# Mixes and routing arithmetic of a fused RWKV and mixture-of-experts kernel moved from VectorE to ScalarE and GpSimd

## The chip, the cores and the metric

The kernel runs on one core of a Trainium2 chip. The metric is the time of one execution on the device in microseconds (us). The engines are TensorE (PE; its weight loads are PEld), VectorE (DVE), ScalarE (ACT), GpSimd (POOL) and SyncE (SP, which here only issues DMAs). Each engine works through its own instructions in order and waits for semaphores that other engines raise.

## What is computed

The input x has 2 sequences of 4096 tokens and 256 channels. A time-mix layer is followed by a layer norm, a mixture of 32 experts (each token goes to its best two) and a second layer norm.

```python
xx = shift(x) - x                                  # the token before, minus this one
m = tanh((x + xx * maa_x) @ maa_w1)                # 4 groups of 32
mw, mk, mv, mr = (m[f] @ maa_w2[f] for f in range(4))
xw, xk, xv, xr = (x + xx * (maa_f + m_f))          # "the mixes", one for each of w, k, v, r
r, k, v = xr @ W_r, xk @ W_k, xv @ W_v             # 16 heads of 16
w = exp(-exp(decay + tanh(xw @ decay_w1) @ decay_w2))
S_t = w_t * S_(t-1) + k_t v_t                      # the scan, along 4096 tokens
y_t = r_t (S_(t-1) + u k_t v_t)
x1 = layernorm(x + layernorm(y; ln_g, ln_b) @ W_o)
logits = x1 @ gate_w + gate_b; top two experts, weights = softmax over the two
pos = running count of the expert's tokens; a token past CAP slots is dropped
out = layernorm(x1 + sum over the two of weight * (gelu(x1 @ w1 + b1) @ w2 + b2))
```

## The kernel before

The program has three blocks: `time_mix` (the scan, the norm and the routing), `experts` and `last_norm`. The change touches `time_mix` alone.

`time_mix` works in 16 chunks of 512 tokens. Channels lie on partitions, in NH = 2 halves of 128. Three things are in work at a time, in one **body**: chunk i is scanned, chunk i+1 is prepared (`stage_a`: mixes, r, k, v and w) and chunk i-1 is finished (`stage_c`: norms, W_o, gate, routing, scatter of its rows to the experts' slots). Bodies 0 to 15 follow a preamble that prepares chunk 0, and a tail that finishes chunk 15.

A body has 16 **pairs** p = 0 to 15, each of two of the 32 scans of a chunk. For a pair TensorE spreads v over the partitions into two PSUM banks (`spread_v`, L563, one pair ahead: pair p+1's spread may start when the scans of pair p-1 are done), VectorE multiplies these by k (L813) and scans them (L820). After every second pair GpSimd multiplies the four scanned states by r (`multiply`, L1040; the eight products of a body are called product 0 to 7), and TensorE sums them (L573). The ring of states has room for four such groups.

Between the pairs stand slots: pair p holds slots 2p and 2p+1, and the tables `AT` and `C_AT` say at which slot a step of `stage_a` or `stage_c` stands on every engine. The steps that matter here:

- `x0`, `x1` (slots 0, 1): TensorE turns the tokens, ScalarE copies them to `xT`. VectorE then subtracts (`xx`, L673, slot 2).
- `hid` (slot 2): ScalarE's tanh and high part; VectorE computes the low part at slot 5 (L687), which the third matmul of the first mix waits for.
- `mw0`, `mw1`, `mk0`, `mk1`, `mv0`, `mv1` (slots 5 to 10) and `mr0`, `mr1` (18, 19): TensorE puts m into one of two PSUM banks `pa`. One slot later VectorE computes (m + maa) * xx into `xm` (L682, which frees the bank) and GpSimd adds x (L1026).
- `dw` (11), `K0`, `K1` (12, 13), `V0`, `V1` (15, 16), `R0`, `R1` (23, 24): matmuls of the mixes; K0 waits for four finished mixes, V0 for six, R0 for eight. TensorE runs them in this order among the spreads: K0, the sum of product 1, K1, then the spread of pair 8.
- V's high part is kept by ScalarE, its low part comes from VectorE three slots later (L693); SP then stacks both by DMA for the next chunk's spreads.
- `norm1` (11), `norm2` (23): ScalarE's root, VectorE's reciprocal and offset (L708, L710), ScalarE's scaling.
- `top` (28), `count` (30), `place` (30): VectorE finds the best two experts, TensorE counts, VectorE computes position, weights and slot in thirteen small instructions (L774 to L799). `scatter` (31, behind the body's last pair): GpSimd issues eight indirect DMAs (L1053) behind product 7.

SP also fills the experts' slots with zeros at the start; those DMAs are issued behind the stacking of chunk 0's v, and the stacking for chunk 1 queues behind them.

## Time and profile before

| | us |
|---|---|
| median of 3 runs (2510.86 to 2529.39) | 2528.02 |
| the profiled execution | 2527.71 |
| its span | 2526.0 |

Busy shares of the span: PE 78%, DVE 77%, POOL 51%, ACT 39%. The time mix takes the first 1515 us or so, the experts and the last norm the rest. In the rows below a name has lost its digits (`vb<-vb,kT` is L813), "x2" means two such instructions, and a bracket tells how long the engine sat idle before and for whom. A body's end means the end of its last scan.

### The profile page before, as it was taken

To read this page: it belongs to the slowest core of one execution; us is meant where nothing else is said; L and a number is where in the kernel's file an instruction comes from. 1 tells how busy PE (TensorE), PEld (TensorE's weight loads), DVE (VectorE), ACT (ScalarE), POOL (GpSimd) and SP (SyncE) were. 2 spreads that over 40 slices of the span, in tenths; PEclk is the share of its full clock that TensorE was granted. 3 is DMA by queue.
4 is the path that set the end of the run, shared out by engine and by line. 5 is a ranking of instruction groups with operands and counts; after the bars stand their busy time and mean duration, and the time that the engine had idled before them with its cause. 6 is when DMAs were issued, how large, how long until landed. Compare 5 with 4: busy or idle time off the path is not lost. (4 is left out here: it accounts for less than half of the span.)

```text
span 2526.0 us, 34986 instructions
## 1 busy us (share of the span) xinstructions
PE 1981.6 (78%) x11174; PEld 1428.1 (57%) x11174; DVE 1948.0 (77%) x3236; ACT 980.7 (39%) x1663; POOL 1282.2 (51%) x762
## 2 busy tenths in 40 slices
PE   5737767867686777677777538999999999999990
PEld 2213333433333333333333228999999999999990
DVE  3949999999999999999999925665666665666645
ACT  2113323322342333333233225545555445555445
POOL 3625656566565556665666432444444444434440
PEclk9968988888898888889888658999999999999995
DMA  3951112111110111121112014544554545544438
GB/s 86 231 119 49 28 42 59 26 36 57 52 31 32 56 25 47 39 55 25 39 35 63 9 36 131 121 117 116 134 125 112 122 114 119 141 115 119 116 61 270
DMA packets 172520, 208.98 MB, mean 83 GB/s; under 512 B 12476, under 2 KB 152160, under 8 KB 172448
## 3 DMA queue, kind: packets, MB, share of 16 engines
q1 hardware_dynamic: 133200, 164.29, 23.5%
q0 software_dynamic: 28672, 34.78, 8.0%
q10 hardware_dynamic: 10576, 9.13, 1.1%
q8 instruction: 23, 0.38, 0.1%
q14 instruction: 49, 0.40, 0.0%
HBM read 118.65 MB, written 75.53 MB: 77 GB/s over the span
## 5 line engine op out<-in xcount | busy, mean ns | idle before, releaser
L1040 POOL TENSOR_TENSOR prod<-S,rT 128x2048 f32<-128x2048 f32 x128 | 536.3, 4191 | 315.1 <-DVE S L820 314.9
L820 DVE TENSOR_TENSOR_SCAN S<-wT,S,vb 128x512 f32<-128x512 f32 x512 | 624.7, 1261 | 0.0
L1238 PE MATMUL up<-x_parts,w_parts 128*128 128x308 f32 x3072 | 464.6, 308 | 1.5 <-DVE x_parts L1349 1.5
L1254 PE MATMUL down<-w_parts,h_parts 128*128 128x256 f32 (+1 forms) x3840 | 464.4, 282 | 0.0
L1254 PEld LDWEIGHTS down<-w_parts,h_parts 128*128 128x128 f32 (+1 forms) x3840 | 458.9, 184 | 2.6
L1238 PEld LDWEIGHTS up<-x_parts,w_parts 128*128 128x128 f32 x3072 | 439.8, 189 | 2.1 <-issue 1.8
L563 PE MATMUL vb<-v_stack,pick_v 128*128 128x512 f32 x512 | 218.7, 513 | 255.9 <-DVE S L820 218.4
L1311 POOL TENSOR_TENSOR ye<-ye,weight 128x256 f32<-128x256 f32 (+1 forms) x160 | 205.8, 1286 | 376.8 <-DVE ye L1401 376.8
L1392 DVE TENSOR_TENSOR h_parts<-h_full,h_parts 128x616 fp32r<-128x616 f32 x256 | 212.5, 830 | 200.8 <-ACT h_parts L1289 200.5
L1289 ACT ACTIVATE h_full<-up,b_now 128x616 f32<-128x616 f32 x256 | 198.7, 776 | 427.9 <-PE up L1238 427.0
L1319 POOL DMA_INDIRECT sums<-ye,sum_at x160 | 280.7, 1754 | 151.1 <-POOL ye L1311 139.1
L813 DVE TENSOR_TENSOR vb<-vb,kT 128x512 f32<-128x512 f32 x512 | 327.6, 685 | 32.5 <-PE vb L563 31.6
L563 PEld LDWEIGHTS vb<-v_stack,pick_v 128*128 128x128 f32 x512 | 93.5, 215 | 360.0 <-DVE S L820 286.2
L1026 POOL TENSOR_TENSOR xm<-xm,xT 128x512 f32<-128x512 f32 x128 | 144.8, 1139 | 233.9 <-DVE xm L682 233.9
L1289 ACT ACTIVATE h_parts<-up,b_now 128x616 fp32r<-128x616 f32 x256 | 196.5, 768 | 0.0
L1401 DVE TENSOR_TENSOR ye<-down,b_sb 128x256 f32<-128x256 f32 (+1 forms) x160 | 68.0, 425 | 161.9 <-PE down L1254 160.5
L1053 POOL DMA_INDIRECT expert_in_rows<-x_row,put_slot x128 | 133.5, 1043 | 93.2 <-DVE put_slot L799 54.4
L573 PE MATMUL ypsum<-prod,sum_y 128*32 128x512 f32 x1024 | 157.6, 691 | 22.8 <-ACT y_sum L945 16.6
L470 PE MATMUL pa<-hid_parts,maa_w_sb 128*128 128x512 f32 x384 | 130.3, 451 | 28.5 <-DVE hid_parts L687 25.1
L470 PEld LDWEIGHTS pa<-hid_parts,maa_w_sb 128*128 128x128 f32 x384 | 71.0, 199 | 79.6 <-DVE hid_parts L687 31.6
L682 DVE SCALAR_TENSOR_TENSOR xm<-pa,mu,xx 128x512 f32<-128x512 f32 x128 | 92.5, 734 | 12.2 <-PE pa L470 12.1
L939 ACT ACTIVATE carry<-S 128x4 f32<-128x4 f32 x128 | 26.0, 203 | 191.9 <-DVE S L820 191.9
(169 smaller groups left out, 2510.6 us busy)
## 6 DMA issues: line engine op xcount, KB each, us to landing
w_raw<-in_L_ffn_w_dram SPq DMA_DIRECT2D x64, 1024.0 KB, 8.8
expert_in_rows<-y_tok SPq DMA_DIRECT2D x10, 1957.5 KB, 27.9
xe<-expert_in_rows SPq DMA_DIRECT2D x32, 522.0 KB
v_stack<-v_parts SPq DMA_DIRECT2D x64, 256.0 KB, 4.5
x_tok<-in_L_attn_x_dram SPq DMA_DIRECT2D x16, 512.0 KB, 4.2
x_res<-in_L_attn_x_dram SPq DMA_DIRECT2D x16, 512.0 KB, 3.5
...
```

The source lines that it names most:

```text
L470: last = pe.matmul(pa_of(f"m{n}{h}"), w2_sb[:, wp, f, h * P:(h + 1) * P], hid_parts[:, hp, :], start=k == 0, stop=k == 2)
L563: pe.matmul(vb[:, p % 2, g, :], pick_v[:, j % JG, :], v_stack[:, par, half, j // JG, :], start=True, stop=True).then_inc(vb_full, 1)
L573: last = pe.matmul(ypsum[32 * g:32 * g + 32, :], sum_y[:, jj, :], prod[:, q % 2, g, :], start=jj == 0, stop=False)
L813: dve.tensor_tensor(vb[:, p % 2, g, :], vb[:, p % 2, g, :], kT[:, par, half, :], ALU.mult).then_inc(kv_done, 1)
L820: dve.tensor_tensor_scan(line[:, 1:TC + 1], wT[:, par, half, :], vb[:, p % 2, g, :], line[:, 0:1], ALU.mult, ALU.add).then_inc(scanned, 1)
L1040: pool.tensor_tensor(prod[:, q % 2], S[:, q % RING, :, 0:TC], rT[:, par, half, None, :].to_broadcast([P, QUAD, TC]), ALU.mult).then_inc(pr ...
L1238: last = pe.matmul(up[:, f % 2, half, 0:HC], w1_parts[:, par, wp, k, f * P:(f + 1) * P], x_parts[:, par, xp, k, half * HC:(half + 1) * HC] ...
L1254: last = pe.matmul(down[0:m, (par * TILES + t) % 2, 0:C], h_parts[:, hp, f, t * P:t * P + m], w2_parts[:, par, wp, f, :], start=(f, n) == ...
L1289: act.activation(out.rearrange("p (a b) -> p a b", a=2), up[:, f % 2, :, 0:HC], ACT.Gelu, bias=b1_now[:, par, f:f + 1]).then_inc(gelu_done, 1)
L1311: pool.tensor_tensor(ye[0:m, par, t, :], ye[0:m, par, t, :], weight[0:m, par, t:t + 1].to_broadcast([m, C]), ALU.mult).then_inc(y_weighed, 1)
L1319: pool.indirect_dma_start(out=sums[:, :], out_offset=bass.IndirectOffsetOnAxis(ap=sum_at[0:m, par, t:t + 1], axis=0), in_=ye[0:m, par, t, ...
L1392: dve.tensor_tensor(h_parts[:, 1, f, :], h_full[:, f % 2, :], h_parts[:, 0, f, :].bitcast(F32), ALU.subtract).then_inc(h_low, 1)
```

## The change

- **The mixes** in three steps: ScalarE adds maa while it copies m from PSUM to `xm` (at the slot of the matmul itself), GpSimd multiplies by `xx` and then adds x, with a wait for itself between. `xx` is computed on GpSimd.
- **Low parts**: tanh writes back into PSUM, `hid`'s and V's low parts read PSUM instead of an SBUF copy, and their PSUM banks are freed by VectorE's low part, so one step later.
- **Offsets** of both norms on ScalarE, as -mean and four one-column multiplications each.
- **Expert weights** on ScalarE: a tanh of half the gap and two scalings replace exp, sum, reciprocal and product.
- **Counts, slots and places** on GpSimd: eight small instructions ahead of the scatter.

```diff
@@ SP @@
-                sp.wait_ge(v_low, stage_value(i, NH, NH))
+                wait_drained(sp, i, "V0")
+                wait_drained(sp, i, "V1")
@@ TensorE @@
-                                if f == 0 and h == 0 and k != 1:
-                                    pe.wait_ge(hid_split, stage_value(i, 2, 1 + hp))
+                                if f == 0 and h == 0 and k == 0:
+                                    pe.wait_ge(hid_split, stage_value(i, 1, 1))
+                                if f == 0 and h == 0 and k == 2:
+                                    wait_drained(pe, i, "hid")
@@ VectorE @@
-                    dve.tensor_tensor(xx[:], xT[:, :, 0:TC], xT[:, :, 1:TC + 1], ALU.subtract).then_inc(xx_done, 1)
...
-                            dve.scalar_tensor_tensor(xm[:, XM_OF[n], h, :], pa_of(f"m{n}{h}"), mu[:, f, h:h + 1],
-                                                     xx[:, h, :], ALU.add, ALU.mult
-                                                     ).then_inc(drained_sem(f"m{n}{h}"), 1)
...
-                    dve.tensor_tensor(hid_parts[:, 1, :], hid[:], hid_parts[:, 0, :].bitcast(F32), ALU.subtract
-                                      ).then_inc(hid_split, 1)
+                    dve.tensor_tensor(hid_parts[:, 1, :], pa_of("hid"), hid_parts[:, 0, :].bitcast(F32), ALU.subtract
+                                      ).then_inc(drained_sem("hid"), 1)
...
-                        dve.tensor_tensor(v_parts[:, 1, h, :], v_full[:, h, :], v_parts[:, 0, h, :].bitcast(F32),
-                                          ALU.subtract).then_inc(v_low, 1)
+                        dve.tensor_tensor(v_parts[:, 1, h, :], pa_of(f"V{h}"), v_parts[:, 0, h, :].bitcast(F32),
+                                          ALU.subtract).then_inc(drained_sem(f"V{h}"), 1)
...
-                dve.scalar_tensor_tensor(offset[:, which, :], mv[:, which, :, 0], -1.0, rstd[:, which, :],
-                                         ALU.mult, ALU.mult).then_inc(s_dve, 1)
@@ ScalarE @@
-                    act.activation(hid[:], pa_of("hid"), ACT.Tanh).then_inc(drained_sem("hid"), 1)
+                    act.activation(pa_of("hid"), pa_of("hid"), ACT.Tanh).then_inc(hid_set, 1)
...
+                        if s == AT[f"m{n}{h}"]:
+                            drain(i, f"m{n}{h}")
+                            if n == "r":
+                                act.wait_ge(a_full, stage_value(i, NA, FA["dw"] + 1))
+                            act.activation(xm[:, XM_OF[n], h, :], pa_of(f"m{n}{h}"), ACT.Identity,
+                                           bias=mu[:, f, h:h + 1]).then_inc(drained_sem(f"m{n}{h}"), 1)
...
+                        for t in range(TPC):
+                            act.activation(offset[:, which, t:t + 1], minus_mean[:, which, t:t + 1], ACT.Copy,
+                                           scale=rstd[:, which, t:t + 1]).then_inc(offset_set, 1)
...
-                    act.activation(ratio[:], gap[:], ACT.Exp).then_inc(ratio_done, 1)
+                    act.activation(ratio[:], gap[:], ACT.Tanh, scale=0.5).then_inc(tanh_done, 1)
+                    act.wait_ge(tanh_done, stage_value(i, 1, 1))
+                    for c, sign in enumerate((-0.5, 0.5)):
+                        act.activation(row_weights[:, :, c], ratio[:], ACT.Identity, bias=half_col[:, 0:1], scale=sign
+                                       ).then_inc(weights_set, 1)
@@ GpSimd @@
+                if s == AT["x1"] + 1:
+                    wait_drained(pool, i, "x0")
+                    wait_drained(pool, i, "x1")
+                    pool.wait_ge(x_moved, stage_value(i, 1, 1))
+                    wait_from(pool, a_full, stage_value(i, NA, 0))
+                    pool.tensor_tensor(xx[:], xT[:, :, 0:TC], xT[:, :, 1:TC + 1], ALU.subtract).then_inc(xx_done, 1)
+                    pool.wait_ge(xx_done, stage_value(i, 1, 1))
...
                             m = xm[:, XM_OF[n], h, :]
+                            pool.tensor_tensor(m, m, xx[:, h, :], ALU.mult).then_inc(weighed, 1)
+                            pool.wait_ge(weighed, stage_value(i, MIX * NH, f * NH + h + 1))
                             pool.tensor_tensor(m, m, xT[:, h, 1:TC + 1], ALU.add).then_inc(mixed, 1)
...
-                    pool.wait_ge(s_dve, stage_value(i, NCH, PUT_AT))
+                    pool.wait_ge(fresh_set, stage_value(i, 1, 1))
+                    pool.tensor_tensor(seen[:], seen[:], fresh[:], ALU.add).then_inc(seen_set, 1)
+                    pool.wait_ge(c_drained, stage_value(i, NCF, 10))
...
+                    pool.tensor_copy(put_slot[:], slot_f[:]).then_inc(placed, 1)
+                    pool.wait_ge(weights_set, stage_value(i, 2, 2))
+                    pool.wait_ge(placed, stage_value(i, NPLACE, NPLACE))
+                    pool.wait_ge(row_moved, stage_value(i, 1, 1))
```

On GpSimd, this is what stands in the kernel before from the last products of a body to product 3 of the next one's (L1040 are the products, L1053 the scatter, L1026 the adds of the mixes):

```order
L1040 TENSOR_TENSOR prod<-S,rT 128x2048 [waits reduced,scanned] x2
L1053 DMA expert_in_rows<-x_row,put_slot 19680x261 [waits s_dve,s_fill]
L1053 DMA expert_in_rows<-x_row,put_slot 19680x261 x7
L1040 TENSOR_TENSOR prod<-S,rT 128x2048 [waits reduced,scanned]
L1026 TENSOR_TENSOR xm<-xm,xT 128x512 [waits a_drained1]
L1026 TENSOR_TENSOR xm<-xm,xT 128x512 [waits a_drained0]
L1040 TENSOR_TENSOR prod<-S,rT 128x2048 [waits reduced,scanned]
L1026 TENSOR_TENSOR xm<-xm,xT 128x512 [waits a_drained1]
L1026 TENSOR_TENSOR xm<-xm,xT 128x512 [waits a_drained0]
L1026 TENSOR_TENSOR xm<-xm,xT 128x512 [waits a_drained1]
L1026 TENSOR_TENSOR xm<-xm,xT 128x512 [waits a_drained0]
L1040 TENSOR_TENSOR prod<-S,rT 128x2048 [waits reduced,scanned] x2
```

The mixes here are single adds, and product 0 stands right behind the scatter.

In the changed kernel the same place begins with the products (here L1045) and goes on with the small instructions that were VectorE's:

```order
L1045 TENSOR_TENSOR prod<-S,rT 128x2048 [waits reduced,scanned] x2
L1053 TENSOR_TENSOR seen<-seen,fresh 128x32 [waits fresh_set]
L1057 TENSOR_SCALAR past<-pos 128x8 [waits c_drained]
L1059 TENSOR_SCALAR slot_f<-x_row 128x8
L1060 COPY x_row<-sum_row 128x4
L1062 TENSOR_TENSOR past<-past,pos 128x8 [waits placed]
L1063 TENSOR_SCALAR sum_row<-sum_row 128x4
L1065 TENSOR_TENSOR slot_f<-slot_f,past 128x8 [waits placed]
L1069 CAST put_slot<-slot_f 128x8 [waits placed]
```

These eight have moved here, with three waits of GpSimd for itself among them.

Behind the scatter (L1078) `xx` now stands ahead of product 0, and every mix has two instructions (L1029, L1031):

```order
L1078 DMA expert_in_rows<-x_row,put_slot 19680x261 x7
L1022 TENSOR_TENSOR xx<-xT 128x1024 [waits x_moved,a_full,a_drained1,a_drained0]
L1045 TENSOR_TENSOR prod<-S,rT 128x2048 [waits reduced,scanned,xx_done]
L1029 TENSOR_TENSOR xm<-xm,xx 128x512 [waits a_drained1]
L1031 TENSOR_TENSOR xm<-xm,xT 128x512 [waits weighed]
L1029 TENSOR_TENSOR xm<-xm,xx 128x512 [waits a_drained0]
L1031 TENSOR_TENSOR xm<-xm,xT 128x512 [waits weighed]
L1045 TENSOR_TENSOR prod<-S,rT 128x2048 [waits reduced,scanned]
L1029 TENSOR_TENSOR xm<-xm,xx 128x512 [waits a_drained1]
L1031 TENSOR_TENSOR xm<-xm,xT 128x512 [waits weighed]
L1029 TENSOR_TENSOR xm<-xm,xx 128x512 [waits a_drained0]
L1031 TENSOR_TENSOR xm<-xm,xT 128x512 [waits weighed]
```

So between product 7 and K's mixes GpSimd has eight small instructions, `xx` and four multiplications more than before. On VectorE, this is what stands before behind the last scans of a body (fresh, position, seen, weights, slot, then u times v, L698, and the jump of the loop):

```order
L776 TENSOR_REDUCE fresh<-hits 128x32
L778 TENSOR_REDUCE pos<-scratch 128x8 [waits s_dve]
L779 TENSOR_TENSOR seen<-seen,fresh 128x32
L782 TENSOR_SCALAR one_more<-ratio 128x4 [waits ratio_done]
L784 RECIPROCAL x_row<-one_more 128x4 [waits s_dve]
L787 TENSOR_SCALAR past<-pos 128x8 [waits c_drained]
L789 SCALAR_TENSOR_TENSOR slot_f<-x_row,pos 128x8
L792 TENSOR_TENSOR x_row<-x_row,ratio 128x4 [waits s_dve]
L795 COPY x_row<-sum_row 128x4
L796 TENSOR_SCALAR sum_row<-sum_row 128x4
L799 TENSOR_TENSOR put_slot<-slot_f,past 128x8 [waits s_dve,scattered]
L698 TENSOR_TENSOR uT<-pa,v_full 128x512 [waits a_full]
```

And in the changed kernel, from the last pair on:

```order
L790 TENSOR_TENSOR vb<-vb,kT 128x512 [waits vb_full] x2
L797 SCALAR_TENSOR_TENSOR S<-wT,S,vb 128x512 [waits kv_done] x2
L770 TENSOR_TENSOR scratch<-pc,onehot 128x128 [waits c_full]
L770 TENSOR_TENSOR scratch<-pc,onehot 128x128
L773 TENSOR_REDUCE fresh<-hits 128x32 [waits seen_set]
L777 TENSOR_REDUCE pos<-scratch 128x8 [waits placed,s_dve]
L697 TENSOR_TENSOR uT<-pa,v_full 128x512 [waits a_full]
L425 UNCONDITIONAL_BRANCH
```

Nine small instructions have left VectorE here, and the two reductions that stay have new waits: for `seen` of the chunk before, and for the places of the chunk before.

## Rows read from the trace of the kernel before

**Rows 1.** Windows of the time mix: busy us by engine, PEclk, DMA share, GB/s.

```profile
600.00:700.00 100.00, 71.96 (x266) 34.41 (x270) 95.82 (x147) 30.48 (x63) 64.80 (x35) 0.85 0.18 53
680.00:684.00 4.00, 3.74 (x14) 1.58 (x14) 3.97 (x6) 0.51 (x2) 3.64 (x1) 0.50 0.30 90
```

**Rows 2.** DVE by line, 0 to 1640 us: busy us, mean ns, idle before.

```profile
L682 DVE SCALAR_TENSOR_TENSOR xm<-pa,mu,xx 128x512 f32<-128x512 f32 x128 | 92.5, 734 | 12.2 <-PE pa L470 12.1
...
L779 DVE TENSOR_TENSOR seen<-seen,fresh 128x32 bf16<-128x32 bf16 x16 | 50.2, 3138 | 0.0
...
L710 DVE SCALAR_TENSOR_TENSOR offset<-mv,rstd 128x4 f32<-128x4 f32 x32 | 40.9, 1278 | 1.1
...
L687 DVE TENSOR_TENSOR hid_parts<-hid,hid_parts 128x512 fp32r<-128x512 f32 x16 | 39.4, 2464 | 6.9 <-ACT hid_parts L863 6.8
...
L693 DVE TENSOR_TENSOR v_parts<-v_full,v_parts 128x512 fp32r<-128x512 f32 x32 | 32.8, 1024 | 7.9 <-ACT v_full L878 7.9
...
L673 DVE TENSOR_TENSOR xx<-xT 128x1024 f32<-128x1024 f32 x16 | 19.3, 1203 | 4.1 <-ACT xT L857 4.1
```

**Rows 3.** Single lines of DVE: duration min/median/max in ns.

```profile
L779 DVE TENSOR_TENSOR seen<-seen,fresh x16: 183/3354/3355, 242.5 to 1500.8; 128x32 bf16<-128x32 bf16 x16
...
L813 DVE TENSOR_TENSOR vb<-vb,kT x512: 666/686/700, 59.1 to 1449.5; 128x512 f32<-128x512 f32 x171
...
L710 DVE SCALAR_TENSOR_TENSOR offset<-mv,rstd x32: 161/844/4170, 191.0 to 1486.4; 128x4 f32<-128x4 f32 x32
```

**Rows 4.** Timeline of DVE: start us, us; last scan pair of bodies 1 and 14.

```profile
239.00 2.44 DVE L820 TENSOR_TENSOR_SCAN S<-wT,S,vb 128x512 f32<-128x512 f32 x2
...
1370.10 2.44 DVE L820 TENSOR_TENSOR_SCAN S<-wT,S,vb 128x512 f32<-128x512 f32 x2
```

**Rows 5.** Timeline of DVE in one body: pair 8, then what follows the last scans.

```profile
641.60 1.26 DVE L813 TENSOR_TENSOR vb<-vb,kT 128x512 f32<-128x512 f32 x2
...
680.12 0.46 DVE L774 TENSOR_TENSOR scratch<-pc,onehot 128x128 f32<-128x128 f32 x2
...
685.14 0.16 DVE L799 TENSOR_TENSOR put_slot<-slot_f,past 128x8 uint32<-128x8 f32 x1
```

**Rows 6.** Timeline of GpSimd (POOL): last product of that body, first and last scatter issue.

```profile
680.36 4.18 POOL L1040 TENSOR_TENSOR prod<-S,rT 128x2048 f32<-128x2048 f32 x1 [6.34 <-DVE S L820]
...
686.18 1.01 POOL L1053 DMA_INDIRECT expert_in_rows<-x_row,put_slot  x1 [1.64 <-DVE put_slot L799]
...
695.67 0.98 POOL L1053 DMA_INDIRECT expert_in_rows<-x_row,put_slot  x1 [0.31 <-issue]
```

**Rows 7.** Lines of GpSimd: ns min/median/max; last row: busy us, mean ns.

```profile
L1026 POOL TENSOR_TENSOR xm<-xm,xT x128: 1081/1092/1473, 34.5 to 1349.4; 128x512 f32<-128x512 f32 x128
...
L1031 POOL TENSOR_TENSOR xx<-rT,kT x32: 1260/1278/1295, 54.2 to 1360.2; 128x512 f32<-128x512 f32 x32
...
L1311 POOL TENSOR_TENSOR ye<-ye,weight x160: 614/1173/1722, 1550.3 to 2461.6; 128x256 f32<-128x256 f32 x128, 112x256 f32<-112x256 f32 x32
...
L1015 POOL IOTA expert_id<- 128x32 f32 x1 | 0.2, 163 | 0.1
```

**Rows 8.** Timeline of TensorE: K0 there, spread of pair 8, wo0, spread after idling.

```profile
633.52 1.98 PE L486 MATMUL pa<-xm,wk_sb 128*128 128x512 f32 x4
...
638.19 0.73 PE L563 MATMUL vb<-v_stack,pick_v 128*128 128x512 f32 x2
...
645.10 1.99 PE L526 MATMUL pc<-wo_sb,yT 128*128 128x256 f32 x8
...
680.26 1.22 PE L563 MATMUL vb<-v_stack,pick_v 128*128 128x512 f32 x2 [3.64 <-DVE S L820]
```

**Rows 9.** Timeline of GpSimd in the preamble: its six mixes of chunk 0.

```profile
34.52 6.34 POOL L1026 TENSOR_TENSOR xm<-xm,xT 128x512 f32<-128x512 f32 x6 [22.91 <-DVE xm L682]
```

**Rows 10.** Timeline of DVE: end of chunk 0 preparation, and the first pair of body 1.

```profile
48.71 0.68 DVE L693 TENSOR_TENSOR v_parts<-v_full,v_parts 128x512 fp32r<-128x512 f32 x1
...
159.07 1.30 DVE L813 TENSOR_TENSOR vb<-vb,kT 128x512 f32<-128x512 f32 x2 [31.61 <-PE vb L563]
```

More of the change, by code:

```diff
@@ L167, in time_mix @@
         xm = sb("xm", [P, 3, NH, TC])
-        hid = sb("hid", [P, TC])
+        e_raw = sb("e_raw", [P, TC])
         hid_parts = sb("hid_parts", [P, 2, TC], F32R)
@@ L256, in time_mix @@
         normed = sem("normed")
-        ratio_done = sem("ratio_done")
+        tanh_done = sem("tanh_done")
+        weights_set = sem("weights_set")
+        placed = sem("placed")
+        row_moved = sem("row_moved")
         scattered = sem("scattered")
@@ L859, in stage_a @@
                     drain(i, "hid")
-                    act.activation(hid[:], pa_of("hid"), ACT.Tanh).then_inc(drained_sem("hid"), 1)
-                    wait_drained(act, i, "hid")
-                    act.activation(hid_parts[:, 0, :], hid[:], ACT.Copy).then_inc(hid_split, 1)
+                    act.activation(pa_of("hid"), pa_of("hid"), ACT.Tanh).then_inc(hid_set, 1)
+                    act.wait_ge(hid_set, stage_value(i, 1, 1))
+                    act.activation(hid_parts[:, 0, :], pa_of("hid"), ACT.Copy).then_inc(hid_split, 1)
+                for f, n in enumerate(MIXES):
+                    for h in range(NH):
+                        if s == AT[f"m{n}{h}"]:
[4 more added lines that the diff above has]
+                                           bias=mu[:, f, h:h + 1]).then_inc(drained_sem(f"m{n}{h}"), 1)
                 if s == AT["dw"]:
```

96 lines of the change are left out of this document (48 added, 48 removed).

## The prediction, made before the changed kernel had run

> **What bounds the kernel now.** I read the windows of the whole span first, to see which engine is full and where. In the time mix VectorE is busy 95.8 of 100 us, TensorE 72.0, GpSimd 64.8 and ScalarE 30.5 [rows 1]; after about 1515 us TensorE is full, and no instruction there changes. So the change is decided in the time mix, and there VectorE sets the end. Bodies 2 to 14 are the steady part: the last scans of body 1 end at 239.00 + 2.44 = 241.4, those of body 14 at 1372.5 [rows 4], so thirteen bodies take 87.0 us each. Next I read VectorE's lines and the spread of their durations, to see what the moved instructions cost and why, and last the timelines of GpSimd and TensorE, to see who comes second.
>
> One thing in the durations explains much. `seen` adds 32 columns in 3.35 us as a rule, and in 0.18 at best; the offset, four columns, takes 0.16 to 4.17. The multiplication by k, 512 columns with one input in PSUM, never leaves 0.67 to 0.70 [rows 3]. The slow ones read two SBUF tiles, and a product on GpSimd takes 4.18 [rows 6]: such an instruction waits until GpSimd's runs out.
>
> **What leaves VectorE, per body.** Eight mixes of 0.73, of which about 0.66 counts since starts overlap: 5.3, and 0.7 of waiting for TensorE before the first. `xx` 1.2. `seen` 3.2. Two offsets 2.5. The rest of the weights and places: from the last scans to put_slot's end pass 5.2 (680.12 to 685.30) [rows 5]; without `seen`, and without the two products (0.46) and two reductions that stay, taken at 1.2 together, 0.8. `hid`'s low part falls from 2.46 to about the 0.69 of the multiplication by k, if an input in PSUM spares it the wait: 1.8; V's first one likewise 0.7 (mean 1.02 of two) [rows 2, 3]. Sum 16.2; VectorE alone would need about 71 us per body. One microsecond comes back, because without `xx` it reaches `hid`'s low part before ScalarE has the high part.
>
> ScalarE gets eight copies, ten short instructions per body for the norms and two for the weights, some 8 us on 30.5 % busy [rows 1]. That lies beside other work; if it did not, the mixes would reach GpSimd later, but GpSimd is later still (below).
>
> **What GpSimd gets, and where that lies.** An add of 512 columns takes 1.09, the multiplication r by k of the same size 1.28 [rows 7]. I take 1.28 for the new multiplication (the nearest row in kind), 0.1 for the wait between, 1.09 for the add: 2.45 a mix instead of 1.09. `xx`, 1024 columns, 2.2. The trace has no small arithmetic on GpSimd. Below is nothing; the nearest rows are an iota of 32 columns, 0.16, and a multiplication of 256 columns by one broadcast column, median 1.17 [rows 7]. I take 0.16, the nearer in size, so 1.3 for eight, 0.3 for three waits, and the 0.9 that lie between put_slot's end and the first issue [rows 5, 6]: 2.5.
>
 By the rule four multiplications ahead of K0 would be 0.8 shorter, and the time 11 us less.
>
> Now the walk, from a body's last scans (0):
>
> - Product 7 runs to 4.4 (it starts 0.24 behind the scans and takes 4.18), the small instructions to 6.9, the eight scatter issues 10.5 (686.18 to 696.65) [rows 5, 6], so to 17.4. Before, they ended at 16.5.
> - `xx` to 19.6, product 0 to 23.8, mw0 and mw1 to 28.7, product 1 to 32.9, mk0 and mk1 to 37.8.
> - K0 on TensorE waits for these four mixes, and behind K0 stand a sum, K1 and the spread of pair 8. From K0's start to that spread took 633.52 to about 638.7, 5.2 [rows 8]. TensorE will have waited some six us before. In the trace, after an idle 3.64 a spread took 1.22 where it takes 0.73 otherwise [rows 8], in a stretch whose granted clock was 0.50, the lower of the two levels (1.2 GHz) [rows 1]. So I let K0's 1.98 grow by 1.3: pair 8 can start at 44.3.
> - VectorE has its pairs 0 to 7 done long before: 3 until pair 0, eight pairs of 3.55, `hid` 1.8, statistics 2.1, so 35.5; even its wait for the root of norm1, which stands behind dw on ScalarE, ends by 33 and lies in this slack. It waits some 7 us.
> - From pair 8 to the last scans took 641.60 to 680.12, 38.5 [rows 5]. Two mixes (1.3), one blocked low part (0.7) and an offset (0.1) go: 36.4. W_o's first product ended 13.6 behind K0's start (645.10 + 1.99) [rows 8], now at 52.7; VectorE wants it at about 52.0 and waits 0.7. The body ends at 44.3 + 36.4 + 0.7 = 81.4.
> - A second way round: mr0 comes to GpSimd at about 55, then product 4, mr1 and R0, so that TensorE's gate product ends near 75 and the body near 82.
>
> I take 82.0 per body: 5.0 less than 87.0, not 16. Where the stall goes: the scans no longer wait for VectorE, they wait for GpSimd's in-order queue by way of K0, and the scatter and `xx` stand in that queue ahead of the mixes.
>
> **The other stretches.** The preamble has no other work to hide GpSimd: six mixes took 6.3, ending at 40.9 [rows 9], and V's low parts ended at 49.4 [rows 10]. Now they take 14.7 and V starts when they end; between nothing and the 8.4 of their growth I take +5, since TensorE was still at K0 when they ended. It counts, because SP issues the zero filling behind V's stacking and body 1 starts when these DMAs let the next stacking through (159.07 after 31.6 of waiting) [rows 10]. Body 1 has no scatter ahead of it, VectorE bounds it: -12. Body 15 prepares no chunk: `seen` 3.2, two offsets of 1.3 to 4.2 [rows 2, 3], the places 0.8: -10. The tail gets four column operations per norm and the small instructions of GpSimd on its path: +2.
>
> **Sum.** Span 2526.0 + 5 - 12 - 13 x 5.0 - 10 + 2 = 2446; the profiled execution adds 1.7 around its span, so 2447.7, and since it stood 0.3 from the median I predict 2447.
>
> **The rivals.**
>
> *GpSimd keeps up, VectorE stays the bound.* For it: 64.8 busy now, about 70 of 82 then, so the queue is not full on average. Against it: the order in that queue and K0's wait. It would need pair 8 to start some 8 us earlier. Gain 15 per body: 2447 - 13 x 10 = 2317.
>
> *GpSimd's small instructions are dear* (slower than before). At the median 1.17 of the broadcast multiplication, eight are 8.1 longer than taken, all on the chain: a body takes 90, the time is 2447 + 105 = 2552. It decides from 0.94 each (6.2 per body eat up the gain). At the largest row, 1.72, it would be 2609. Against it: that multiplication has 256 columns, runs beside other VectorE work, and its shortest is 0.61.
>
> *VectorE is blocked behind the later products.* Product 6 runs until about 75 by the second way, and the instructions of `top` (74 to 77) read two SBUF tiles (the equality and the hits); before, GpSimd stood idle there. Blocked for the whole of a product they lose up to 4.2 per body, on the path: 2447 + 54 = 2501. The page SBUF — State Buffer of the Trainium skill (section Who interferes with whom) says of these: a VectorE instruction with two SBUF inputs contends with a GpSimd one that reads SBUF, and the later one is blocked to the end. The trace agrees (3.35 against 0.18 for `seen`). Perfetto Trace Analysis (section Optimizing Scalar/DVE Operations) warns for that reason that moving work between the two might not help; for VectorE's scans and multiplications by k the trace gives no sign of that, since they read PSUM.
>
> *The change does nothing for the blocked low parts* (PSUM or not). Then `hid`'s low part stays at up to 3.7; the mixes on GpSimd start only at 23.8, so this is hidden, and the time stays 2447.
>
> **How the numbers follow.** The walk 0.57 (2400 to 2490: a body of 78.5 to 85.5); VectorE bounds or nearly so 0.15 (below 2400); blocked at `top` 0.14 (2490 to 2510); dear instructions 0.14 (2510 to 2610). About 1% (25 us) is what a measurement of this kernel can tell from no change, so faster means under 2503: the walk, the first rival and half of the third, 0.78. Within 1%: the rest of the third and the nearer half of the dear case, 0.14. Slower: 0.08. The range leaves out 0.09 at either end: 2340 to 2530.
>
> **What would show it.** In the changed profile: VectorE's lines lose the long `seen` and offset, and `hid`'s low part stays near 0.7; VectorE idles some 7 us per body, on one multiplication by k, behind TensorE's spread of pair 8, and TensorE before it on GpSimd's add of mk1 at K0; GpSimd is busy near 85 of 100 us between 300 and 1300; eight small GpSimd instructions take about 2.5 with the first issue; bodies end 82 apart. It is wrong if VectorE stays above 95 of 100 (first rival), or if the time from product 7's end to the first issue is over 6 us (second), or if the equality in `top` takes over 1 us (third).

## The result, and the profile after

The changed kernel takes 2439.2 us (median; 2438.4 to 2441.6), the kernel before, on the same chip, 2522.0 (2510.9 to 2529.4). The ratio is 0.968, 95% interval 0.963 to 0.972: faster by 3.2%. Predicted was 2447. The profiled execution has a span of 2439.8 us against 2526.0.

First the windows of the time mix (busy us by engine, then PEclk, DMA share, GB/s), to be read beside [rows 1].

```profile
600.00:700.00 100.00, 77.48 (x303) 37.66 (x303) 82.51 (x128) 42.53 (x95) 80.74 (x51) 0.87 0.13 37
680.00:684.00 4.00, 0.00 (x0) 0.00 (x0) 4.00 (x6) 2.85 (x9) 3.84 (x5) 0.52 0.01 2
```

No engine is full any more. VectorE fell from 95.8 to 82.5 of 100 us, and GpSimd rose from 64.8 to 80.7. Between 680 and 684 TensorE does nothing at all, and its granted clock falls to 0.52, about its lower level (1.2 GHz).

VectorE's lines from 240 to 1290 us (busy us, mean ns, then the idle time ahead of them and its releaser), to be read beside [rows 2].

```profile
L790 DVE TENSOR_TENSOR vb<-vb,kT 128x512 f32<-128x512 f32 x410 | 262.5, 686 | 54.3 <-PE vb L577 53.3 <-issue 0.9
...
L692 DVE TENSOR_TENSOR v_parts<-pa,v_parts 128x512 fp32r<-128x512 f32 x26 | 17.8, 686 | 0.1
...
L686 DVE TENSOR_TENSOR hid_parts<-pa,hid_parts 128x512 fp32r<-128x512 f32 x13 | 8.8, 676 | 5.6 <-ACT hid_parts L840 5.6
...
L761 DVE TENSOR_TENSOR onehot<-expert_id,x_row 128x128 f32<-128x128 f32 x24 | 5.9, 288 | 0.4
```

The low parts that now read PSUM are short: 0.68 for `hid` where it was 2.46, 0.69 for V where it was 1.02 (low_from_sbuf below shows that PSUM is the cause for V only). The multiplication by k waits 53.3 us for TensorE's spreads, 4.1 on average in each of 13 bodies: that wait is new.

Now one body on GpSimd (start us, us), from the last product of body 6 on, beside [rows 6]. VectorE goes on behind the last scans at 646.50.

```profile
646.66 4.19 POOL L1045 TENSOR_TENSOR prod<-S,rT 128x2048 f32<-128x2048 f32 x1 [6.51 <-DVE S L797]
650.80 0.24 POOL L1053 TENSOR_TENSOR seen<-seen,fresh 128x32 bf16<-128x32 bf16 x1
...
652.68 0.19 POOL L1069 CAST put_slot<-slot_f 128x8 uint32<-128x8 f32 x1 [0.17 <-POOL slot_f L1065]
653.79 1.07 POOL L1078 DMA_INDIRECT expert_in_rows<-x_row,put_slot  x1 [0.92 <-POOL put_slot L1069]
...
662.85 0.97 POOL L1078 DMA_INDIRECT expert_in_rows<-x_row,put_slot  x1 [0.30 <-issue]
663.84 1.91 POOL L1022 TENSOR_TENSOR xx<-xT 128x1024 f32<-128x1024 f32 x1
666.02 4.26 POOL L1045 TENSOR_TENSOR prod<-S,rT 128x2048 f32<-128x2048 f32 x1 [0.27 <-POOL xx L1022]
...
675.05 4.17 POOL L1045 TENSOR_TENSOR prod<-S,rT 128x2048 f32<-128x2048 f32 x1
...
682.91 1.09 POOL L1031 TENSOR_TENSOR xm<-xm,xT 128x512 f32<-128x512 f32 x1
```

The same body on TensorE (K0, the spread of pair 8 behind K1, R0), beside [rows 8], and on VectorE, beside [rows 5].

```profile
684.06 3.41 PE L499 MATMUL pa<-xm,wk_sb 128*128 128x512 f32 x4 [6.31 <-POOL xm L1031]
...
689.82 1.03 PE L577 MATMUL vb<-v_stack,pick_v 128*128 128x512 f32 x2
...
709.60 1.98 PE L499 MATMUL pa<-xm,wr_sb 128*128 128x512 f32 x4 [1.45 <-POOL xm L1031]
```

```profile
679.35 0.18 DVE L707 RECIPROCAL rstd<-rstd 128x4 f32<-128x4 f32 x1 [3.80 <-ACT rstd L899]
690.65 1.30 DVE L790 TENSOR_TENSOR vb<-vb,kT 128x512 f32<-128x512 f32 x2 [4.02 <-PE vb L577]
```

GpSimd's last mix of k ends at 684.00, K0 starts at 684.06 after TensorE has idled 6.31 us, and takes 3.41 where it took 1.98; pair 8 starts at 690.65. VectorE waits twice on the way, 3.80 us for norm 1's root (behind dw on ScalarE, dw behind the mixes of w) and 4.02 for the spread: 7.8 us in this body. This is one of the five bodies between 2 and 14 in which VectorE also loses 2.2 us at the loop's turn and 1.0 ahead of `hid`'s low part. In the other eight it comes to the root that much earlier and, as a rule, waits some 7.3 us for it:

```profile
597.28 0.18 DVE L707 RECIPROCAL rstd<-rstd 128x4 f32<-128x4 f32 x1 [7.35 <-ACT rstd L899]
```

The root's row starts 32.6 to 32.9 us behind the last scans in all thirteen, pair 8 at 44.0 to 44.6. On average VectorE waits 6.0 for the root and 4.1 for the spread: 10.1 us per body.

### The profile page after: what moved, and what is told of

Same layout as the page of the kernel before. It is cut to its first block and busy times, and to the rows that moved or that the text cites. A ratio compares the mean times of both kernels' runs of the same rounds, so it can differ in the third digit from the quotient of the medians.

```text
span 2439.8 us, 35469 instructions
## 1 busy us (share of the span) xinstructions
PE 1939.1 (79%) x11174; PEld 1413.2 (58%) x11174; DVE 1714.3 (70%) x2917; ACT 1101.0 (45%) x1983; POOL 1493.3 (61%) x1034
## 5 line engine op out<-in xcount | busy, mean ns | idle before, releaser
L1045 POOL TENSOR_TENSOR prod<-S,rT 128x2048 f32<-128x2048 f32 x128 | 535.4, 4189 | 128.6 <-DVE S L797 125.5
L587 PE MATMUL ypsum<-prod,sum_y 128*32 128x512 f32 x1024 | 163.7, 717 | 93.3 <-POOL prod L1045 63.5
L1029 POOL TENSOR_TENSOR xm<-xm,xx 128x512 f32<-128x512 f32 x128 | 163.1, 1274 | 67.1 <-ACT xm L847 67.1
L847 ACT ACTIVATE xm<-pa,mu 128x512 f32<-128x512 f32 x128 | 88.1, 688 | 186.9 <-PE pa L483 185.3
L499 PE MATMUL pa<-xm,wk_sb 128*128 128x512 f32 x128 | 86.3, 813 | 91.7 <-POOL xm L1031 91.7
L1078 POOL DMA_INDIRECT expert_in_rows<-x_row,put_slot x128 | 126.7, 990 | 51.8 <-issue 38.0
L1031 POOL TENSOR_TENSOR xm<-xm,xT 128x512 f32<-128x512 f32 x128 | 139.7, 1092 | 10.0
```

The costliest lines, as they stand in the source:

```text
L587: last = pe.matmul(ypsum[32 * g:32 * g + 32, :], sum_y[:, jj, :], prod[:, q % 2, g, :], start=jj == 0, stop=False)
L1029: pool.tensor_tensor(m, m, xx[:, h, :], ALU.mult).then_inc(weighed, 1)
L1045: pool.tensor_tensor(prod[:, q % 2], S[:, q % RING, :, 0:TC], rT[:, par, half, None, :].to_broadcast([P, QUAD, TC]), ALU.mult).then_inc(pr ...
```

## The experiments

All kernels but `mixes_only` start from the changed one. Times are medians; each kernel was compared with runs of the kernel before in its own batch (medians 2520 to 2527), and the ratio is to those. "To pair 8" goes from the end of a body's last scans to the first scan of pair 8 of the next body, "to the end" from there to its last scans; body, and these two, are read from the traces, the body as the mean of bodies 2 to 14, the two parts as typical values. The width of the intervals comes mostly from the kernel before (2510 to 2540), and the batches ran on different chips, so a small difference between two changed kernels is read from their bodies too.

| kernel | us | ratio, 95% interval | body | to pair 8 | to the end |
|---|---|---|---|---|---|
| before | 2520 to 2527 | 1 | 87.0 | 47.6 to 52.4 | 37.4 |
| changed | 2439.2 | 0.963 to 0.972 | 82.0 | 45.3 | 36.7 |
| mixes_only | 2504.4 | 0.989 to 0.994 | 85.3 | 44.4, 46.1 | 42.2, 38.0 |
| mixes_back | 2417.7 | 0.951 to 0.964 | 79.7 | 40.1 to 42.5 | 37.5 to 39.6 |
| mixes_half | 2376.5 | 0.934 to 0.947 | 76.9 | 38.8 to 41.3 | 35.9 to 37.8 |
| extra_ahead | 2491.4 | 0.982 to 0.990 | 85.3 | 48.7 | 36.7 |
| extra_behind | 2466.6 | 0.973 to 0.981 | 83.7 | 45.3, 46.4 | 37.9 |
| low_from_sbuf | 2490.9 | 0.982 to 0.990 | 85.5 | 46.4 | 38.7 |
| prod1_late | 2439.3 | 0.959 to 0.972 | 81.7 | 43.6 | 38.4 |
| warm_k0 | 2443.6 | 0.963 to 0.971 | 81.9 | 43.8, 45.5 | 37.9, 36.6 |
| prod4_late | 2453.1 | 0.967 to 0.977 | 82.5 | 45.3 to 46.8 | 36.7 |
| prod1_4_late | 2416.4 | 0.953 to 0.963 | 79.9 | 41.9, 43.6 | 36.6, 37.8 |
| mixes_w | 2397.6 | 0.946 to 0.955 | 78.4 | 41.7 | 36.8 |
| mixes_w_1_4_late | 2372.1 | 0.939 to 0.944 | 76.6 | 40.6 | 36.0 to 36.5 |

### What the mixes bring, alone and with the rest

**mixes_back**: everything of the change but the mixes (the edit is shortened).

```diff
 VectorE:  + dve.tensor_tensor(xx[:], xT[:, :, 0:TC], xT[:, :, 1:TC + 1], ALU.subtract)
           + dve.scalar_tensor_tensor(xm[:, XM_OF[n], h, :], pa_of(f"m{n}{h}"), mu[:, f, h:h + 1],
           +                          xx[:, h, :], ALU.add, ALU.mult)
 ScalarE:  - act.activation(xm[...], pa_of(f"m{n}{h}"), ACT.Identity, bias=mu[:, f, h:h + 1])
 GpSimd:   - pool.tensor_tensor(xx[:], ...)   - pool.tensor_tensor(m, m, xx[:, h, :], ALU.mult)
```

> The changed kernel with the mixes and xx as before (VectorE drains and multiplies, GpSimd only adds); all other parts of the change stay. Theory (K0 waits for GpSimd's in-order queue): VectorE takes back 5.3 + 0.7 for the mixes and 1.2 for xx, GpSimd's queue ahead of K0 loses xx (1.9) and four multiplications (5.4), so VectorE bounds the body again at about 71 + 7 = 78 us instead of 82.0; 13 bodies give 52 back, the preamble 4: about 2385 us, faster than the changed kernel. Rival (what VectorE is relieved of is what counts, and the mixes are nearly half of it): giving 7 of 16 us back lengthens a body, 2475 us or more, slower than the changed kernel.

Measured 2417.7, 21 us faster than the changed kernel: the move of the mixes, taken by itself out of this kernel, costs time. The bodies, 79.7 against 82.0, say the same. VectorE no longer waits for pair 8 and is busy 74.8 us of a body; it sets the end again. Its need can be worked out: in the changed kernel a body is 82.0 with 10.1 of waiting, so 71.9 of its own; eight mixes of 0.66 and `xx` 1.2 come on top, the 0.4 that it waits on average ahead of `hid`'s low part goes: 78.0, as I had expected. The bodies take 1.7 more because VectorE waits 2.0 for TensorE's m ahead of the mixes, where I had counted 0.7. That is 22 of the 33 us by which my 2385 was too low; the rest lies outside these bodies: body 1 is 3 us longer, what follows body 15 is 3.5 longer, and the 4 of the preamble did not come back.

**mixes_only**: the kernel before with the mixes and `xx` moved, and nothing else.

> The kernel before with the mixes and xx alone moved to ScalarE and GpSimd; counts, slots, places, weights, offsets and low parts stay on VectorE as before. Theory: the queue is the changed kernel's, less about 1.2 us since VectorE makes the slots beside product 7; a body takes 81 to 84, and with nothing spared in body 15 the time is about 2460 us. So the mixes alone bring some 65 us, the rest alone (other run) some 140, both together 85. Rival (the parts add up): mixes 45 and the rest 40, so about 2480 here and 2485 in the other run.

Measured 2504.4, a body of 85.3: 1.7 won instead of the 3 to 6 that I expected, and above the 2480 of the rival. The lines of VectorE from 240 to 1290 us show one half of the cause:

```profile
L678 DVE TENSOR_TENSOR v_parts<-v_full,v_parts 128x512 fp32r<-128x512 f32 x24 | 46.7, 1947 | 0.3 <-issue 0.3
L764 DVE TENSOR_TENSOR seen<-seen,fresh 128x32 bf16<-128x32 bf16 x13 | 43.1, 3312 | 0.0
L695 DVE SCALAR_TENSOR_TENSOR offset<-mv,rstd 128x4 f32<-128x4 f32 x24 | 37.8, 1576 | 0.8
```

V's low parts take 1.95 on average and the offset 1.58 (1.05 and 1.09 before, in the same stretch), `seen` still 3.31: with GpSimd fuller, these instructions of VectorE, which read two SBUF tiles, lose 2.8 us more per body. The other half is the wait for the spread of pair 8, which is new here too: 2.6 us per body on average. So 1.7 for the mixes alone, 7.3 for the rest alone (87.0 - 79.7), and 5.0 together: the parts don't add.

**mixes_half**: as mixes_back, for the mixes of w and k only (and `xx`); those of v and r stay on ScalarE and GpSimd.

> The changed kernel with xx and the mixes of w and k as before on VectorE; those of v and r drained on ScalarE and finished on GpSimd. Theory: the queue ahead of K0 is 1.9 + 5.4 us shorter, so pair 8 no longer waits; VectorE has 71 + 1.2 + 2.7 + the wait for hid, about 75.5 to 77 a body, 2439 - 13 x 6 = about 2360 us. Rival (TensorE, busy 63 us a body with its waits for V and R, takes over as the bound): a body stays at 79 or more, 2400 us.

Measured 2376.5, 63 us below the changed kernel. By the same count VectorE needs 71.9 + 4 x 0.66 + 1.2 - 0.4 = 75.3, and it waits 0.7 ahead of its mixes and 0.8 for norm 1's root, together 76.8; the bodies take 76.9, and GpSimd's queue ahead of K0 is short enough to stay out of the way. The windows of mixes_back and of mixes_half, 600 to 700 us:

```profile
600.00:700.00 100.00, 78.58 (x305) 38.44 (x305) 92.96 (x151) 39.11 (x89) 62.71 (x39) 0.90 0.17 48
```

```profile
600.00:700.00 100.00, 78.38 (x325) 37.94 (x325) 93.32 (x160) 45.17 (x104) 72.71 (x46) 0.89 0.14 43
```

In both VectorE is busy 93 of 100 us; the second gets some 4% further through its bodies in that time (76.9 us each instead of 79.7).

### Is it GpSimd's queue ahead of K0?

**extra_ahead** and **extra_behind**: two additions of 512 columns on GpSimd per body, into a tile that nothing else needs, ahead of `xx`, or behind product 6. (The edit is shortened; in both GpSimd also waits once, at its start, for the weights to be loaded.)

```diff
+for k in range(2):
+    pool.tensor_tensor(spare_out[:], wr_sb[:], wk_sb[:], ALU.add)      # ahead: just before xx; behind: slot 28
```

> The changed kernel with two more GpSimd additions per body, 512 columns each (2.2 to 2.6 us together), of two weight tiles into an unused tile, ahead of xx (between the scatter and product 0). Theory: they stand in the queue that K0 waits for, so every one of the 14 steady bodies takes 2.2 to 2.6 longer: 2439 + 33 = about 2472 us. Rival (VectorE's waits have another cause): no change.

> The same two additions per body at another place of GpSimd's queue, behind product 6 (slot 28), where GpSimd idles 6.5 us until the last scans. Theory: they are free, 2439 us, save up to 1.3 a body (18 us) if VectorE's equality or hits, which read two SBUF tiles, fall behind one of them. Rival (GpSimd's total of 80 busy us in 100 is the bound): as dear as ahead of xx, 2472 us.

Ahead, the two took 2.70 us, and every body 3.3 more: K0 and pair 8 moved with them, and K0 slowed from 3.41 to 3.78, although TensorE had idled no longer ahead of it.

```profile
682.15 2.70 POOL L1022 TENSOR_TENSOR spare_out<-wr_sb,wk_sb 128x512 f32<-128x512 f32 x2
```

```profile
704.98 3.78 PE L501 MATMUL pa<-xm,wk_sb 128*128 128x512 f32 x4 [6.32 <-POOL xm L1037]
```

Behind, where GpSimd idles over 6 us per body, the same work still cost 1.7 us a body. It is not the queue that pays, but VectorE: 1.2 of the 1.7 fall behind pair 8. GpSimd's row, then VectorE's at that moment:

```profile
733.45 2.69 POOL L1037 TENSOR_TENSOR spare_out<-wr_sb,wk_sb 128x512 f32<-128x512 f32 x2
```

```profile
735.02 1.47 DVE L763 TENSOR_TENSOR onehot<-expert_id,x_row 128x128 f32<-128x128 f32 x2
```

The two equality comparisons (`onehot`, two SBUF inputs) take 1.47 where they take 0.49 otherwise, and are over just after the second addition has ended (736.49 against 736.14). The gap of the two best, ahead of them, takes 0.42 instead of 0.14 behind the first addition; the two make up the 1.2. So a microsecond ahead of K0 costs its full length or more, one in GpSimd's idle time about two thirds.

### Why shorter ways to K0 brought nothing

**prod1_late**: product 1 goes behind the mixes of k.

```diff
-                    if p % 2 == 1:
+                    if p % 2 == 1 and p != 3:
                         multiply(i, par, p // 2)
+                    if p == 4:
+                        multiply(i, par, 1)
```

> The changed kernel with one thing moved in GpSimd's queue: product 1 stands behind the mixes of k instead of ahead of them. No work is added or taken away. Theory: K0 is released 4.2 us earlier, the sum of product 1 and K1 behind it then wait for product 1 instead; pair 8 starts 3 us earlier, a body takes 79, the time is about 2400 us. Rival (the sum of GpSimd's work, not its order, is what bounds): no change, 2439 us.

Measured 2439.3: nothing won. Pair 8 did start earlier, by 1.7 us (43.6 instead of 45.3), not by the 3 that were expected, and the 1.7 was lost again behind pair 8 (38.4 instead of 36.7). Both losses go with TensorE's clock. One body escaped them: in body 3 K0, the sum, K1 and R0 took 1.98, 1.07, 1.98 and 1.99, pair 8 came at 41.8, and the body took 79.6, close to the 79 expected. In bodies 4 to 14 the sum takes 1.9 and K1 2.7 to 2.9 (granted clock 1.00 from 354 to 358 us in body 3, 0.50 from 762 to 766 in body 8). K1 in body 3:

```profile
356.96 1.98 PE L499 MATMUL pa<-xm,wk_sb 128*128 128x512 f32 x4
```

TensorE (K0, the sum, R0) and VectorE in body 8:

```profile
759.45 2.95 PE L499 MATMUL pa<-xm,wk_sb 128*128 128x512 f32 x4 [2.19 <-POOL xm L1031]
763.58 1.94 PE L587 MATMUL ypsum<-prod,sum_y 128*32 128x512 f32 x8 [1.18 <-POOL prod L1045]
...
787.50 3.68 PE L499 MATMUL pa<-xm,wr_sb 128*128 128x512 f32 x4 [1.46 <-POOL xm L1031]
```

```profile
768.53 1.30 DVE L790 TENSOR_TENSOR vb<-vb,kT 128x512 f32<-128x512 f32 x2 [2.37 <-PE vb L577]
...
797.28 1.30 DVE L790 TENSOR_TENSOR vb<-vb,kT 128x512 f32<-128x512 f32 x2 [1.52 <-PE vb L577]
```

R0 takes 3.68 where it took 1.98 in the changed kernel, and VectorE waits 1.52 for the spread of pair 14 behind it. The granted clock differs there (changed kernel, then prod1_late, a stretch with R0 in each):

```profile
710.00:715.00 5.00, 3.76 (x10) 1.51 (x8) 4.40 (x7) 3.92 (x12) 5.00 (x2) 1.00 0.00 0
```

```profile
705.00:710.00 5.00, 4.42 (x8) 2.01 (x9) 4.16 (x6) 2.26 (x5) 4.62 (x2) 0.66 0.00 0
```

**warm_k0**: five more products into K0's PSUM tile ahead of K0, overwritten by K0, so that TensorE doesn't idle before it.

```diff
+for _ in range(5):
+    pe.matmul(pa_of("K0"), w_sb[:, 0, 0:P], xT[:, 0, 1:TC + 1], start=True, stop=True)
```

> The changed kernel with five more matmuls of 512 columns (about 0.5 us each pass, 4.9 us together) on TensorE just ahead of its wait for the mixes of K0, into the bank that K0 then overwrites; their result is unused. They fill most of the 6.3 us that TensorE idles. Theory: K0 took 3.48 us behind that idle time where it took 1.98 before, in a stretch whose granted clock fell to about the lower level; with TensorE busy until shortly before it, it takes 2.0, a body 1.4 less, the time 2439 - 19 = 2420 us. Rival (K0 is slow for another reason, or the added matmuls come late): no change or a few us more.

Measured 2443.6, no gain, by a like exchange. TensorE's rows of one body (K0, a sum of products, the spread of pair 14), VectorE's pair 14, and the window around it:

```profile
605.06 1.98 PE L502 MATMUL pa<-xm,wk_sb 128*128 128x512 f32 x4 [2.04 <-POOL xm L1034]
...
635.36 1.78 PE L590 MATMUL ypsum<-prod,sum_y 128*32 128x512 f32 x8 [2.00 <-ACT y_sum L944]
...
637.84 1.20 PE L580 MATMUL vb<-v_stack,pick_v 128*128 128x512 f32 x2
```

```profile
638.65 1.30 DVE L793 TENSOR_TENSOR vb<-vb,kT 128x512 f32<-128x512 f32 x2 [1.19 <-PE vb L580]
```

```profile
636.00:640.00 4.00, 4.00 (x20) 1.98 (x12) 2.81 (x5) 0.99 (x2) 3.73 (x2) 0.63 0.35 121
```

In eight of the thirteen bodies K0 is back at 1.98, so its 3.41 was the clock, and pair 8 comes 1.5 earlier (43.8); in the other five K0 takes 3.7 behind the same five products, and pair 8 comes at 45.5. But where K0 is fast the clock falls near R: here behind it (0.63; the sum takes 1.78 where it took 1.06, pair 14's spread 1.20 where it took 0.71), in two bodies in R0 itself (3.44 and 3.53). VectorE waits 1.2 for pair 14, and the end comes 1.2 later (37.9 instead of 36.7).

**prod1_4_late** and **prod4_late** were made to see whether R0's way is what takes the gain back: product 4 goes behind the second mix of r, so that R0 can start 4.2 us earlier, with product 1 moved too, and without.

> Moving product 1 behind the mixes of K alone brought pair 8 from 45.3 to 43.6 us behind the last scans, and the stretch from pair 8 to the last scans grew from 36.7 to 38.4: in that trace R0 took 3.68 us instead of 1.98 and VectorE waited 1.52 us for the spread of pair 14, behind R's products on TensorE. Here product 4 also goes behind the second mix of r, so that R0 starts some 4.2 us earlier. Theory (the way over mr0, product 4, mr1 and R0 took the gain back): the 1.7 us per body are kept, a body takes 80.3, the time is 2439 - 13 x 1.7 = 2417. Rival (the body's 82.0 has another cause that the order of the products does not touch): 2439, no change.

> Product 4 alone goes behind the second mix of r; product 1 stays where the change has it. Theory (two ways round of nearly the same length, K0's the longer one): pair 8 stays at 45.3 us behind the last scans, VectorE waits only some 1 us between pair 8 and the last scans (norm 2's root 0.82, the attention output's row 0.30), so at most 0.5 us a body is won: 2433 to 2439. Rival (the way over R0 alone sets the body): R0 starts 4.2 us earlier and the body loses 2 us or more, 2413 or less.

With both moved 2416.4, as the theory had it (2417). VectorE no longer waits long for pair 14, though K1 is still slow in the body shown:

```profile
753.74 3.36 PE L499 MATMUL pa<-xm,wk_sb 128*128 128x512 f32 x4
...
774.99 1.88 PE L499 MATMUL pa<-xm,wr_sb 128*128 128x512 f32 x4
```

```profile
757.56 1.30 DVE L790 TENSOR_TENSOR vb<-vb,kT 128x512 f32<-128x512 f32 x2 [1.76 <-PE vb L577]
...
785.06 1.30 DVE L790 TENSOR_TENSOR vb<-vb,kT 128x512 f32<-128x512 f32 x2 [0.18 <-PE vb L577]
```

With product 4 alone 2453.1: not the gain of the rival, and 14 slower than the changed kernel, which neither expected (the intervals of the two overlap). The time to the end stays 36.7, so R0's way alone is not the bound; to pair 8 it takes up to 1.5 more in some bodies, in which K0 takes 3.78 and K1 2.29, and that accounts for some 6 of the 14. The rest lies ahead of body 2, in body 15 and behind it, and was not followed up.

So an earlier pair 8 was kept where R0 stayed fast: in body 3 of prod1_late, and in every body of prod1_4_late, in which TensorE does not idle ahead of R0 and R0 takes 1.88. That TensorE fell to the lower clock at R0 or behind it just when R0 came earlier is read from the rows; why it did was not tried: ahead of R0 it idled 1.42 to 1.48 in the changed kernel from body 3 on and 1.44 to 1.47 in prod1_late.

A further way lies close behind K0's, and no run here was made for it: in the changed kernel and in these four norm 1's root reaches VectorE 32.6 to 33.9 us behind the last scans, and from there pair 6 and pair 7 take it 7.3. By a shorter way to K0 alone the multiplication of pair 8 could not come before 40.0, where it comes at 44.1 in the changed kernel.

### The low parts

**low_from_sbuf**: `hid` and V's low parts read SBUF copies again, as in the kernel before.

```diff
-hid_parts[:, 1, :], pa_of("hid"), hid_parts     +hid_parts[:, 1, :], hid[:], hid_parts
-v_parts[:, 1, h, :], pa_of(f"V{h}"), v_parts    +v_parts[:, 1, h, :], v_full[:, h, :], v_parts
```

> The changed kernel with the low parts of hid and V read from SBUF copies as before, all else kept. Theory: both input tiles are in SBUF again, so they wait behind GpSimd's instructions: hid's up to 3.7 us, hidden in the wait for pair 8; V's two up to 1.3 more than 0.7 each, on the path behind pair 8: a body takes 0.5 to 2 more, 2446 to 2467 us. Rival (PSUM inputs do nothing): no change, and the instructions take 0.7 as now.

Measured 2490.9, 52 us slower than the changed kernel and beyond both expectations. The lines (240 to 1290 us) and the two V parts of one body:

```profile
L693 DVE TENSOR_TENSOR v_parts<-v_full,v_parts 128x512 fp32r<-128x512 f32 x24 | 46.1, 1920 | 0.2
...
L687 DVE TENSOR_TENSOR hid_parts<-hid,hid_parts 128x512 fp32r<-128x512 f32 x13 | 8.8, 680 | 1.2 <-ACT hid_parts L841 1.1
```

```profile
714.89 2.63 DVE L693 TENSOR_TENSOR v_parts<-v_full,v_parts 128x512 fp32r<-128x512 f32 x1
...
721.59 1.31 DVE L693 TENSOR_TENSOR v_parts<-v_full,v_parts 128x512 fp32r<-128x512 f32 x1
```

V's parts were blocked, 1.92 on average instead of 0.69: 2.5 of the 3.5 us per body, behind pair 8, where VectorE has no slack. The first one shown ends at 717.52, 0.55 us after two products of GpSimd (716.97). That the input in PSUM spares V's parts the wait, which the prediction took from the multiplication by k, is shown by this pair of kernels. `hid`'s part was not blocked (0.68), though it read two SBUF tiles: at that time GpSimd only issues the scatter now. In the kernel before it ran beside product 0 (in one body it ended at 616.17, the product at 615.60). So `hid` owes its gain to the time at which it runs, not to PSUM.

### Better kernels

**mixes_w**: `xx` and the multiplications of the w mixes on VectorE, the rest as changed. **mixes_w_1_4_late**: that, with products 1 and 4 moved as above.

> The differences xx and the two mixes of w go back to VectorE, the six mixes of k, v and r stay on GpSimd. Theory (GpSimd's queue ahead of K0 is too long, and VectorE has room for a part of it): ahead of K0 GpSimd loses xx 1.9 and two mixes of 2.4, so pair 8 could start 6.7 us earlier, at 38.6 behind the last scans; VectorE reaches it at 35.5 + 1.2 + 1.4 = 38.1. With 36.7 from there to the last scans a body takes 75 to 77, the time is 2439 - 13 x 6 = 2361 (2350 to 2385), as good as with both w and k on VectorE (2376). Rival (the ways behind K0, mr0 to R0, hold the body, or VectorE's two mixes are blocked by products): a body of 80 or more, 2413 or more.

> The two edits that each gained are put together: xx and the w mixes' multiplications on VectorE (2397.6 by itself), and products 1 and 4 behind the mixes of k and r on GpSimd (2416.4 by itself). In the trace of the first, K0 starts 33.5 us behind the last scans with product 1 (4.2) right ahead of the mixes of k, and pair 8 starts at 41.6; VectorE could be there at 38. Theory (GpSimd's queue ahead of K0 and of R0 sets the body until VectorE does): K0 starts at 29.3, product 1 ends at 33.5, its sum and K1 take 3.1, so pair 8 starts near 38.5, 3 us earlier; a body takes 75.4, the time is 2398 - 13 x 3 = 2359 (2350 to 2370), below the 2376 of the kernel with w and k on VectorE. Rival (K0, K1 or R0 fall into stretches at the lower granted clock, 1.4 to 1.8 us each, and take half the gain or more back): 2378 to 2398.

mixes_w came to 2397.6, between theory and rival: K0 started 33.7 behind the last scans, 3.9 earlier, not 6.7, since the additions of the w mixes stay on GpSimd, which I had counted as gone, and K0 still ran slow.

```profile
741.28 2.96 PE L500 MATMUL pa<-xm,wk_sb 128*128 128x512 f32 x4 [3.05 <-POOL xm L1043]
```

The combined kernel came to 2372.1, the fastest with mixes_half (2376.5; the runs of the two overlap). K0 and K1 ran at 1.88 and 1.98 there but for two bodies (K0 3.08 in body 5, K1 3.23 in body 6), so the rival's mechanism hardly occurred; pair 8 came at 40.6, and VectorE didn't wait for its spread. It waits for norm 1's root instead, 3.8 in the bodies without the loop's turn and 0.8 in those with it from body 7 on:

```profile
727.06 0.18 DVE L724 RECIPROCAL rstd<-rstd 128x4 f32<-128x4 f32 x1 [3.76 <-ACT rstd L916]
```

From there pair 6 and pair 7 take 7.2 to pair 8. So the way over the root holds the bodies of this kernel at 76.7, and my 38.5 for pair 8, which left it out, was 2 us too early. No run tried to shorten that way.

## Why the prediction was right

The span fell by 86.2 us, predicted were 80. The last scans of bodies 1 and 14 and the first pair of body 1, beside [rows 4, 10]:

```profile
163.26 1.30 DVE L790 TENSOR_TENSOR vb<-vb,kT 128x512 f32<-128x512 f32 x2 [29.82 <-PE vb L577]
...
233.50 2.44 DVE L797 TENSOR_TENSOR_SCAN S<-wT,S,vb 128x512 f32<-128x512 f32 x2
```

```profile
1299.56 2.44 DVE L797 TENSOR_TENSOR_SCAN S<-wT,S,vb 128x512 f32<-128x512 f32 x2
```

- **The walk of GpSimd** (in the body shown, from 646.50 as 0; predicted in brackets): product 7 to 4.4 (4.4), put_slot to 6.4 and the first issue at 7.3 (6.9), scatter to 17.3 (17.4), `xx` to 19.3 (19.6), product 0 to 23.8 (23.8), mixes of w to 28.6 (28.7), product 1 to 32.7 (32.9), mixes of k to 37.5 (37.8). K0 longer by 1.4 (1.3). Pair 8 at 44.2 (44.3). GpSimd is busy 80 of 100 us between 300 and 1200 (near 85).
- **The unknown price**: the eight small instructions take 0.18 to 0.26 each; 0.16 was the right neighbour, 1.17 the wrong one, and the rival of dear instructions is out. The multiplication takes 1.27, the price of r by k.
- **From pair 8 to the end**: 37.8 against 36.4 + 0.7. **The body**: 82.0 (82.0), gain 5.0 (5.0), 65 us over thirteen bodies. That it agrees to a tenth is in part luck: the walk by itself summed to 81.4, the 82.0 was the figure of the second way, and that way does not hold VectorE here (it does not wait for pair 14). The 0.6 is the stretch behind pair 8, which was put 0.7 too short: norm 2's root, 0.8 of waiting, was left out.
- **The waiting of VectorE**: 10.1 on average (some 7). The prediction's own terms would have given 8.8, from 35.5 to 44.3, and VectorE was 1.5 earlier than that. 6.0 of it lie at norm 1's root, which I had put into slack; the wait ended at 32.9, as foreseen ("by 33"), and it only takes the place of waiting for pair 8.
- **VectorE alone**: predicted about 71, or 71.9 by the walk's 35.5 and 36.4; measured 82.0 - 10.1 = 71.9 on average, 74.2 in the bodies with the loop's turn and 70.6 in most of the others. It decided nothing here, since VectorE is not the bound.
- **`hid`'s low part**: it fell to 0.68 as predicted, but not for the reason that the prediction gave, an input in PSUM; low_from_sbuf has 0.68 from SBUF too. The size was right by luck, the reason held for V.
- **Blocked at `top`**: the comparisons stayed at 0.29 each, because product 6 ended before them. extra_behind shows that the mechanism is real: there they were hit.
- **The second way**: mr0 at 54.0 (55), R0 from 63.1, its end in time. It ends close behind the first, as predicted: product 4 alone gained nothing, and once pair 8 came earlier a slow R0 on this way took the gain back. I forgot it myself when I expected 2400 of prod1_late.
- **The other stretches**: body 1's first pair 4.2 later (5); body 1 itself 72.6 against 82.3, -9.7 (-12); body 15 with all behind it -15.7 (-10 + 2). Sum 4.2 - 9.7 - 65.1 - 15.7 = -86.3. The last term is the one that was mis-sized: body 15 itself lost 13.3, since its two offsets had taken 4.16 each, the upper end of what I gave, and what follows it got 2.3 shorter instead of 2 longer. That is where the 6 us between 80 and 86 come from, with the 2 of body 1 the other way.

The place of the stall was the point: some 15 us per body left VectorE (87.0 to 71.9 of its own) and 5 came back as time, because the bound moved to GpSimd's in-order queue. mixes_back shows how far: with the mixes left where they were, the other edits are worth 7.3.
